# The front of a Mamba and mixture-of-experts layer on eight cores: another load order, convolution taps spread by a matmul, one half of dt in PSUM

## The edit

The loads are issued in another order, and the 512 KB of taps repeated on all partitions become one line of 4 KB: it lands in row 0 of a tile that VectorE has cleared, and a matmul of full height against a tile of ones spreads it to all partitions, in PSUM. The 14 matmuls that kept TensorE busy at the start (`WARM = 14`) become 6, with pairs of them put elsewhere. ScalarE loads its activation table before the first weights arrive. On VectorE the statistics of the own x come after the scaled tap weights, and the bias product ahead of the normalisation. The own x is transposed ahead of the b and dt projections, and ScalarE's one-hot copy and small weight scalings move ahead of the tanh of u. In the dt stage the order of the halves changes, dt of half 1 and dt*u of half 1 are written to PSUM, and ScalarE copies the latter to SBUF, after VectorE's first product, where it copied from SBUF to PSUM. The running sum takes a tile of zeros as its second operand. The diff, without the declarations:

```diff
--- before.py
+++ after.py
@@ -102,7 +101,7 @@
 
         fw = sb("fw", first_n)
         rw = sb("rw", rest_n)
-        convk = sb("convk", taps * inner)
+        gates = sb("gates", W)
         trow = sb("trow", 2 * inner + 2 * T)
         cbias = sb("cbias", inner, rows=taps + 1)
         hi_dt = sb("hi_dt", H)
@@ -159,6 +158,7 @@
         hc = sb("hc", HC * SW[0])
 
 
+        tap_row, tap_ones = gates[:, 0:taps * inner], c_rest[:, 0:P]
         u_plain = hs[:, 0:T + HALO]
         u_conv = hc[:, 0:T]
         wplain = hc[:, T:T + P]
@@ -168,7 +168,7 @@
             return [sb(f"{name}{j}", per_token * tokens[j]) for j in range(SUBS)]
 
         ysb = [trow[:, H * AT[j]:H * AT[j] + SW[j]] for j in range(SUBS)]
-        g = [convk[:, H * AT[j]:H * AT[j] + SW[j]] for j in range(SUBS)]
+        g = [gates[:, H * AT[j]:H * AT[j] + SW[j]] for j in range(SUBS)]
         r, x1, xn1T, acc = (two(n, 1) for n in ("r", "x1", "xn1T", "acc"))
         xc, fin = r, acc
         lg, order, lex, comb = (two(n, n_exp, ST) for n in ("lg", "order", "lex", "comb"))
...
@@ -316,6 +317,10 @@
 
             return half(sq1, h) if c == BEFORE else half(GU[OWN], h)
 
+        def dt_at(c, h):
+
+            return half(GA, 1) if c == BEFORE and h == 1 else half(dt, h)
+
         def u_before_tanh(c, h):
             return u_conv if c == BEFORE and h == 0 else half(GU[c], h)
 
...
@@ -348,10 +353,11 @@
         @block.sync
         def _(sp):
             sp.dma_start(tiles(xt[0][:, :]), x_c[0]).then_inc(x_loaded[0], 16)
+            sp.wait_ge(row_cleared, 1)
+            sp.dma_start(tap_row[0:1, :], tap_line).then_inc(line_loaded, 16)
+            sp.dma_start(trow[0:taps + 1, :], tap_rows).then_inc(rows_loaded, 16)
+            sp.dma_start(fw[:, :], first_w).then_inc(first_loaded, 16)
             sp.dma_start(tiles(xt[1][:, :]), x_c[1]).then_inc(x_loaded[1], 16)
-            sp.dma_start(fw[:, :], first_w).then_inc(first_loaded, 16)
-            sp.dma_start(convk[:, :], tap_cols).then_inc(cols_loaded, 16)
-            sp.dma_start(trow[0:taps + 1, :], tap_rows).then_inc(rows_loaded, 16)
             sp.dma_start(rw[:, :], rest_w).then_inc(rest_loaded, 16)
             for c in range(2):
 
...
@@ -410,7 +416,6 @@
             gp.memset(act_const[:, 0:1], o1)
             gp.memset(act_const[:, 1:2], o2)
             gp.memset(act_const[:, 2:3], ln_hi)
-            gp.memset(no_carry[:, :], 0.0)
             gp.memset(u_plain[:, T:T + HALO], 0.0)
             gp.memset(xnT[BEFORE][:, T:T + HALO], 0.0)
             gp.memset(halves(later[:, :])[:, :, 0:1], 0.0).then_inc(zeroed, 1)
@@ -425,7 +430,7 @@
             halo.then_inc(halo_ready, 1)
 
             pool.wait_ge(rest_loaded, 16)
-            gp.tensor_scalar(rest("w_rcb"), rest("w_rcb"), 0.5, 1.0, ALU.mult, ALU.mult).then_inc(w_ready, 1)
+            pool.wait_ge(conv_done, 1)
             gp.tensor_scalar(rest("wout"), rest("wout"), 0.25, 1.0, ALU.mult, ALU.mult)
             gp.tensor_scalar(half_bz[:, :], rest("bias_z"), 0.5, 1.0, ALU.mult, ALU.mult)
             pool.wait_ge(first_loaded, 16)
...
@@ -549,6 +554,8 @@
                 act.wait_ge(xnT_done, c + 1)
                 ac.activation(xnT_tokens(c), XT[c][:, :], ACT.Copy).then_inc(xnT_taken, 1)
 
+            act.wait_ge(warm_ready, 1)
+            ac.activation(no_carry[:, :], zeros[:, 0:H], ACT.Tanh).then_inc(table_loaded, 1)
             act.wait_ge(first_loaded, 16)
             ac.activation(wplain[:, :], first("win", 0, P), ACT.Copy, scale=first("nscale")).then_inc(wplain_ready, 1)
             take_xnT(BEFORE)
@@ -561,25 +568,28 @@
 
             act.wait_ge(rest_loaded, 16)
             ac.activation(rest("a_log"), rest("a_log"), ACT.Exp).then_inc(a_exp, 1)
+            ac.activation(rest("w_rcb"), rest("w_rcb"), ACT.Copy, scale=0.5).then_inc(w_ready, 1)
+            ac.activation(onehot[:, :].rearrange("p (s m) -> p s m", s=states),
+                          rest("pick").unsqueeze(2).to_broadcast([P, states, P]), ACT.Copy).then_inc(onehot_ready, 1)
+            act.wait_ge(a_exp, 1)
+            ac.activation(rest("a_log"), rest("a_log"), ACT.Copy, scale=-1.0).then_inc(a_ready, 1)
             for h in range(H):
                 u_half(BEFORE, h)
             take_xnT(OWN)
-            act.wait_ge(a_exp, 1)
-            ac.activation(rest("a_log"), rest("a_log"), ACT.Copy, scale=-1.0).then_inc(a_ready, 1)
-            ac.activation(onehot[:, :].rearrange("p (s m) -> p s m", s=states),
-                          rest("pick").unsqueeze(2).to_broadcast([P, states, P]), ACT.Copy).then_inc(onehot_ready, 1)
             projections(BEFORE)
             bound_dt(BEFORE, 0)
             exp_dt(BEFORE, 0)
             bound_dt(BEFORE, 1)
+            squares_dt(BEFORE, 0)
             exp_dt(BEFORE, 1)
-            for h in range(H):
-                squares_dt(BEFORE, h)
+            squares_dt(BEFORE, 1)
             act.wait_ge(a_ready, 1)
-
-            def dtu_to_psum():
-                act.wait_ge(dtu_ready, 1)
-                ac.activation(DTU1, half(dtu[BEFORE], 1), ACT.Copy).then_inc(dtu_second, 1)
+            act.wait_ge(xnT_taken, 2)
+
+            def dtu_to_sbuf():
+                act.wait_ge(dtu_second, 1)
+                act.wait_ge(db_vector, 1)
+                ac.activation(half(dtu[BEFORE], 1), DTU1, ACT.Copy).then_inc(dtu_ready, 1)
 
             for s in range(states):
 
@@ -591,7 +601,7 @@
                                          scale=rest("a_log", h * states + s, 1))
                 last.then_inc(reach_done, 1)
                 if s == 0:
-                    dtu_to_psum()
+                    dtu_to_sbuf()
                 for at, piece in OWN_PIECES:
                     if s == at:
                         piece()
...
@@ -646,6 +656,7 @@
                 if n == states:
                     act.wait_ge(last_open, 1)
                 if n < 2:
+                    act.wait_ge(table_loaded, 1)
                     ac.activation(halves(flat_decay(n))[:, :, 0:1], no_carry[:, :].unsqueeze(2), ACT.Copy)
                 m = n - SAVE
                 if 0 <= m < states:
...
@@ -721,14 +732,20 @@
                        start=True, stop=True).then_inc(dtx_done, 1)
 
             pe.wait_ge(warm_ready, 1)
-            keep_clock(WARM, half(Y, 1))
+            keep_clock(6, half(Y, 1))
+            pe.wait_ge(line_loaded, 16)
+            pe.wait_ge(ones_ready, 1)
+            for k in range(0, taps * inner, T):
+                last = mm(HT[:, k:k + T], tap_ones, tap_row[:, k:k + T], start=True, stop=True)
+            last.then_inc(taps_spread, 1)
             transpose_x(BEFORE)
+            keep_clock(2, half(Y, 1))
             project_u_plain()
             project_u(BEFORE, 1)
+            keep_clock(2, half(Y, 1))
             transpose_x(OWN)
+            project_rcb(BEFORE)
             keep_clock(2, half(Y, 1))
-            project_rcb(BEFORE)
-            keep_clock(4, half(Y, 1))
             project_dt(BEFORE)
             for h in range(H):
                 project_u(OWN, h)
...
@@ -912,10 +929,10 @@
             def dt_of(c, h):
                 dve.wait_ge(dt_half, H * c + h + 1)
                 dve.wait_ge(e_square, 2 * (H * c + h) + 2)
-                ve.scalar_tensor_tensor(half(dt, h), half(sq2, h), k2, square_of(c, h), ALU.add, ALU.mult).then_inc(dt_ready, 1)
-
-
-            for c in range(2):
+                ve.scalar_tensor_tensor(dt_at(c, h), half(sq2, h), k2, square_of(c, h), ALU.add, ALU.mult).then_inc(dt_ready, 1)
+
+
+            def stats_x(c):
                 dve.wait_ge(x_loaded[c], 16)
                 stats("x", c, TT, lambda t: tile(xt[c], t))
 
...
@@ -923,15 +940,23 @@
                 dve.wait_ge(rstd_done["x"], c + 1)
                 normalize("x", c, TT, lambda t: tile(xn[c], t), lambda t: tile(xt[c], t), TT, xn_ready)
 
-            normalize_x(BEFORE)
-            dve.wait_ge(cols_loaded, 16)
-            for k in range(taps):
-                last = ve.scalar_tensor_tensor(wu[:, k * inner:(k + 1) * inner], first("win", 0, inner), first("nscale"),
-                                               convk[:, k * inner:(k + 1) * inner], ALU.mult, ALU.mult)
-            last.then_inc(wu_ready, 1)
+            def tap_weights(k):
+                return ve.scalar_tensor_tensor(wu[:, k * inner:(k + 1) * inner], HT[:, k * inner:(k + 1) * inner],
+                                               first("nscale"), first("win", 0, inner), ALU.mult, ALU.mult)
+
+            ve.memset(tap_row, 0.0).then_inc(row_cleared, 1)
+            ve.memset(tap_ones, 1.0).then_inc(ones_ready, 1)
+            stats_x(BEFORE)
             dve.wait_ge(rows_loaded, 16)
             ve.tensor_tensor(cbias[0:taps + 1, :], trow[0:taps + 1, 0:inner], trow[0:taps + 1, inner:2 * inner],
                              ALU.mult).then_inc(cbias_ready, 1)
+            normalize_x(BEFORE)
+            dve.wait_ge(taps_spread, 1)
+            dve.wait_ge(first_loaded, 16)
```

(30 more changed lines are left out.)

## The computation

```python
x = x + layernorm(mamba(layernorm(x)))
x = x + layernorm(moe(layernorm(x)))          # 8 experts, the best 2 by a softmax gate

def mamba(x):                                  # 128 channels in, 256 inner, 16 states
    xn = x * rsqrt(mean(x * x) + 1e-6) * norm_scale
    u, z = split(xn @ in_proj_w + in_proj_b)
    u = silu(causal_depthwise_conv(u, conv_kernel) + conv_bias)       # 4 taps
    dt = (u @ dt_in_w + dt_in_b) @ dt_out_w + dt_out_b + dt_bias      # rank 64
    dt = clip(softplus(dt), 0.001, 0.1)
    b, c = tanh(u @ b_proj_w + b_proj_b), tanh(u @ c_proj_w + c_proj_b)
    a = -exp(a_log)
    h[t] = exp(dt[t] * a) * h[t - 1] + dt[t] * u[t] * b[t]            # per channel and state
    y[t] = sum over states of h[t] * c[t], + u[t] * d
    return x + (y * silu(z)) @ out_proj_w + out_proj_b

def moe(x):
    return sum over experts e of combine[:, e] * (relu(x @ W1[e]) @ W2[e])
```

## The kernel as it stood

| What | Value |
|---|---|
| time, median of 3 runs | 171.46 us |
| time of the profiled execution | 171.73 us |
| span of that execution on the page; on core 7, which the trace rows show | 169.1 us; 169.4 us |
| busy: PE, DVE, ACT, POOL | 117.7, 133.6, 93.5, 90.8 us |
| chain that ended last: PE, issue, DVE, ACT, DMA | 32%, 21%, 20%, 18%, 4% of the span |
| granted clock of TensorE, mean per core | 0.759 to 0.775 |

### Profiler output for the unedited kernel

The page is one execution under the profiler, slowest core; times in us unless marked ns, Lnnn a source line. Parts: engine busy times, 40 slices in busy tenths (PEclk is TensorE's granted clock), DMA queues, the critical chain, the costliest instruction groups (busy, mean ns, idle before and its releaser), DMA issues.

```text
span 169.1 us, 2624 instructions; the slowest of 8 cores (167.4 to 169.4 us)
## 1 busy us (share of the span) xinstructions
PE 117.7 (70%) x508; PEld 71.5 (42%) x508; DVE 133.6 (79%) x295; ACT 93.5 (55%) x221; POOL 90.8 (54%) x94
## 2 busy tenths in 40 slices
PE   5749999972791004017677677895798989999970
PEld 2224433320220001005456446675356667778970
DVE  0843633979987899999999999999999895755742
ACT  0053489366899997775647745559206823333320
POOL 4454030159999969999977789100349200110082
PEclk9975999998555555555555555569999999999998
DMA  3930004999956950610000000000000000000002
GB/s 108 209 142 0 0 3 62 272 324 283 327 242 139 382 225 0 203 47 0 0 0 0 2 0 0 4 2 0 0 2 2 4 0 2 0 4 0 0 2 62
DMA packets 3849, 12.91 MB, mean 76 GB/s; under 512 B 341, under 2 KB 1877, under 8 KB 2810
## 3 DMA queue, kind: packets, MB, share of 16 engines
q1 hardware_dynamic: 3834, 12.75, 24.8%
HBM read 12.43 MB, written 0.33 MB: 75 GB/s over the span
## 4 chain that ended last, share of the span: by engine, by line
PE 32%; issue 21%; DVE 20%; ACT 18%; DMA 4%; DVEq 1%; ACTq 1%; SPq 1%; POOLq 0%; POOL 0%
PE Y L674 8%; PE G L831 8%; PE HT L819 7%; DVE hs L1016 6%; DVE hc L1026 5%; DMA fw<-first_w 4%; ACT Y L590 4%; PE G L703 3%; ACT G L590 2%; DVE early L948 1%; DVE db L999 1%; ACT CB L590 1%; PE G L743 1%; PE G L692 1%; ACT e_x L509 1%
## 5 line engine op out<-in xcount | busy, mean ns | idle before, releaser
L674 PE MATMUL Y<-fw,hc 128*128 128x128 f32 x128 | 29.4, 379 | 14.1 <-DVE hc L1026 14.0
L674 PEld LDWEIGHTS Y<-fw,hc 128*128 128x128 f32 x128 | 21.9, 199 | 24.6 <-issue 23.9
L474 POOL TENSOR_TENSOR db<-dtu,b_bc 128x768 f32<-128x768 f32 x16 | 29.1, 1852 | 4.3 <-DVE hs L1016 3.9
L455 POOL TENSOR_TENSOR db<-dtu,b_bc 128x1024 f32<-128x1024 f32 x8 | 19.6, 2452 | 3.4 <-DVE dtu L961 1.8
L831 PE MATMUL G<-w_sb,hT 128*128 128x128 f32 x128 | 17.4, 279 | 0.3 <-ACT hT L625 0.3
L819 PE MATMUL HT<-xn1T,w_sb 128*128 128x384 f32 (+1 forms) x64 | 16.9, 386 | 0.0
L831 PEld LDWEIGHTS G<-w_sb,hT 128*128 128x128 f32 x128 | 15.7, 191 | 1.0 <-issue 0.4
L387 POOL TENSOR_SCALAR rs_r<-mv_r 128x3 f32<-128x3 f32 (+1 forms) x2 | 0.6, 282 | 28.8 <-DVE mv_r L863 28.8
L452 POOL TENSOR_TENSOR db<-dtu,b_bc 128x512 f32<-128x512 f32 x8 | 10.2, 1274 | 8.4 <-DMA b_bc<-b_rows 8.4
L629 ACT ACTIVATE hT<-HT 128x384 f32<-128x384 f32 x16 | 7.7, 489 | 11.9 <-PE HT L819 11.9
L1016 DVE TENSOR_TENSOR_SCAN hs<-HT,db 128x770 f32<-128x770 f32 x8 | 14.0, 1754 | 0.0
(11 more groups left out here) (174 smaller groups left out, 258.6 us busy)
## 6 DMA issues: line engine op xcount, KB each, us to landing
b_bc<-b_rows SPq DMA_DIRECT2D x6, 1024.0 KB, 9.1
b_bc<-b_rows SPq DMA_DIRECT2D x4, 512.0 KB, 6.2
w_sb<-w SPq DMA_DIRECT2D x2, 1024.0 KB, 19.2
rw<-rest_w SPq DMA_DIRECT2D x1, 513.5 KB, 8.6
convk<-tap_cols SPq DMA_DIRECT2D x1, 512.0 KB, 8.1
fw<-first_w SPq DMA_DIRECT2D x1, 327.0 KB, 7.0
xt<-x_before SPq DMA_DIRECT2D x1, 256.0 KB, 3.1
xt<-x_own SPq DMA_DIRECT2D x1, 256.0 KB, 4.2
```

What stands on the lines that cost most here:

```text
L455: last = gp.tensor_tensor(halves(big(db, s)), halves(dtu[BEFORE][:, :]), b_bc[:, s * T:(s + 1) * T].unsqueeze(1).to_broadcast([P, H, T]), ...
L474: gp.tensor_tensor(halves(flat_db(n))[:, :, 1:], of_sub(dtu[OWN], j), part(b_bc[:, s * T:(s + 1) * T], j).unsqueeze(1).to_broadcast([P, H, ...
L674: return mm(dst, src, first("ident"), start=start, stop=stop, is_transpose=True)
```

## Measured

The kernel now needs 2.7% less time.

The changed kernel is faster: ratio 0.9734 of the time before, 95% interval 0.9685 to 0.9784. Of 171.8 us that is 4.6 us; the three executions that the ratio rests on took 167.1 to 167.8 us. In the other three, the profiled one among them, some cores ran at a lower clock throughout (here cores 2 and 3, at 0.70) and the kernel took 172.8 to 173.3 us, so the profile is read without these two cores, on core 7 as before the change.

What follows compares the result with a forecast made beforehand. The prediction took the latency of a serial chain in the first 37 us, not any engine's throughput, as the bound. Its terms, 2.8 + 0.5 + 0.3 + 0.4 = 4.0 us saved, gave 167.4 us, range 165.4 to 169.3.

Steps and rivals of the forecast that it cites:

- The waiting: Tap passes: without the 512 KB load ahead of them they start near 11 us instead of 13.87, 2.8 us sooner.
- The clock: Tap passes: 5.25 us at a lowered clock, 3.70 in the later copy; fewer gaps give back about 0.5 us.
- The table load: ScalarE's 1.28 us load leaves the path to the transposed x; plain projection starts about 0.9 us sooner, ends near 11.
- The one-hot copy ahead of the rank read: ScalarE: this copy no longer stands ahead of the rank read at 23.26 us, worth some 0.3 us.
- The dt stage: Second stage: dt*u directly in PSUM and earlier squaring give VectorE 1 to 2 us; GpSimd gains little; counted 0.4 us.
- The way to a slower kernel: Shorter warm-up keeps TensorE's clock low through all projections, ScalarE's new wait stalls the state loop: about 172.5 us; slower 0.05.

## Afterwards

### Why the predicted time was right, and which of its terms were not

The forecast was 167.4 us (165.4 to 169.3), 4.0 us less than before; the kernel became 4.6 us faster (ratio 0.9734, interval 0.9685 to 0.9784).

**The main cause.** The load of 512 KB of repeated taps held up the tap passes, the eight long matmuls that fold the convolution into the projection of u and that every later stage waits for. With this load, the old order of the loads and of VectorE's work around it and the old warm-up put back in the changed kernel, it took 0.9948 of the time before: 3.7 of the 4.6 us were gone. It costs in two ways. One is the late start: with the load put back and filler matmuls that kept the passes at 3.60 to 3.67 us on every core, the kernel took 0.9876, 2.4 us more than the changed one; a part of this is the fillers' own, as on the slowest core they held the passes up to 14.71 us. The other is TensorE's clock: fillers in the idle time of the kernel before, and nothing else, brought it to 0.9848, 2.6 us less, though a smaller setting, which left 0.79 us open ahead of the plain projection, won nothing (0.997). The shares do not add up to the whole, as the slowest of eight cores counts. The median core (the middle of the spans of all cores in the executions counted) went from 168.2 to 164.2 us, and stood at 166.3 with the load put back, at 165.8 with the fillers added to that, and at 167.2 in the kernel before with fillers alone: for it the load is about half of the gain, and the rest of the 3.7 us falls to single cores that start late or lose their clock. The old orders went back together with the taps, so their own part is not told apart.

**The waiting, forecast 2.8 us.** Right in where the wait would go: the scaling of the tap weights was said to follow the normalisation at about 8.5 us, with the passes at about 11 us; they came at 8.24 and 10.55 us, the passes on core 7 3.3 us sooner. But the sum hid a piece of clock in this term. A plain projection that starts 0.9 us sooner than at 10.54 us and takes its old 2.04 us ends at 11.7 us, not near 11; it took 1.10 us, and the passes followed it without a gap, with the weights ready at 9.90 us. By an estimate from these rows, 0.9 of the 3.3 us are the shorter projection, and 2.4 us the wait.

**The clock, forecast 0.5 us.** This term was mis-sized, by a factor of three on core 7: the passes took 3.60 us instead of 5.25, 1.65 us less, and the shorter projection of the term above adds 0.9. The forecast had 5.25 and 3.70 us and took a third of the difference, because it expected the clock to recover only in part. The granted clock was 1.00 up to 31 us on the six cores. The Trainium skill, "TensorE: Matmul & The Clock Gate", section "What's actually happening", puts it as "the default state is throttled, and activity releases the throttle"; the traces agree in part, with 1.10 us of plain projection where the engine had been idle for 0.41 us and 2.04 us on core 7 of before, where it had been idle for 1.43 us. Idle time alone does not settle it: another core of before kept full clock behind the same 1.43 us, and with the dt stage and ScalarE's part put back three cores ran the projection to rank, b and c in 3.36 to 3.65 us instead of 1.95, one of them behind 0.31 us of idle time and 14.1 busy us out of 14.9.

**A loss that the forecast did not have.** The passes with their bias matmuls end 4.98 us sooner (15.19 instead of 20.17), but the second silu of u only 4.32 us (17.33 instead of 21.65). VectorE is still in the convolution of the other half and in the normalising of the own x, and the product of the first half starts only at 16.05 us, behind them. So 0.66 us of what TensorE won is not passed on.

**The table load, said to start the plain projection 0.9 us sooner.** Only partly this. The projection did start 0.9 us sooner on core 7 (9.61 instead of 10.54), but the first weights alone landed 0.69 us sooner (7.53 instead of 8.22), with the taps gone from the loads and the own x behind them. With the table loaded behind the first weights again (and ScalarE's other moves and the dt stage as before) the cores started the projection at 9.28 to 10.23 us, against 9.40 to 9.94 in the changed kernel. It cost nothing on the four cores where the weights landed by 6.9 us, as TensorE was still at the transposes; on the four where they landed at 7.6 to 7.9 us ScalarE's copy started 0.28 to 0.65 us behind the transposes instead of about 0.1.

**The one-hot copy ahead of the rank read, 0.3 us.** The wait is shown, its worth in time is not. The rank read, ScalarE's copy of the rank-64 part, came 0.36 to 0.37 us behind the end of its projection on every core before and comes about 0.10 us behind it now, waiting for TensorE and not for ScalarE's own work; with ScalarE's part put back it was 0.24 us on core 7. On core 7 this 0.26 us is used up at once, as the projection now ends 1.50 us behind the second silu of u instead of 1.25.

**The dt stage, counted as 0.4 us.** Direction right, size half. VectorE's first product came 1.9 us sooner against the rank read, within the 1 to 2 us that were said, and GpSimd's first full product 0.6 us later, as the copy that it needs now waits for VectorE. From the first rank read to the one for the own tokens, in the state loop, it is 20.8 us on the six cores after instead of 21.6 to 21.7 us before, and with the dt stage put back alone the kernel took 168.40 us, 0.9 us more by the ratio.

**The way to a slower kernel**, a shorter warm-up that leaves the clock low, did not come about: the spreading matmuls took the place of the fillers (4.70 to 7.15 us), and the granted clock stayed at 1.00.

So the time was right partly by luck: on core 7, from whose rows the forecast was made, 3.32 us of earlier start, 1.65 of clock, -0.66 of the new limit and 0.88 of the dt stage make 5.2 us, where the forecast had 2.8, 0.5, 0.3 and 0.4. Three terms were too small, a loss was missing, and core 7 was the slowest core of before in the profile and so won more than the rest: the time fell by 4.6 us, the median core by 4.0.

### What to carry to other kernels

Where one engine's first long work waits for a load, look at the granted clock of that work as well as at the length of the wait, and price the clock from two copies of the same matmuls in the trace. When the slowest of several cores is the metric, compare the start of a step on all cores: a step tied to a late load differs from core to core, and the sum falls to the worst one. Before adding fillers check that the gap before the first real matmul is bridged too; fillers that start at a lowered clock hold back what they were meant to speed up.

### What the runs showed of the hardware

- The same program and nearly the same idle times gave full clock on some cores and half on others: in the kernel before four of eight cores ran the plain projection in 1.10 to 1.32 us and four in 2.04 to 2.05 us, behind 1.09 to 1.43 us of idle time in the first group and 1.06 to 1.43 in the second. With the 512 KB load put back in the changed kernel six ran the passes in 3.67 us, one in 4.00 and one in 5.37 us.
- Work without a long gap did not protect the clock: with the dt stage and ScalarE's part put back, TensorE on core 0 had been at full clock and busy for 14.1 of 14.9 us, stood idle for 0.31 us, and then ran four matmuls in 3.65 us at a clock of 0.54; core 7, idle for the same 0.31 us, took 1.96 us.
- VectorE and GpSimd held each other up in the running sum with two SBUF operands, and the one that started second was the one that stretched. In the kernel before the sum started 0.19 us behind GpSimd's product and took 2.15 us; with fillers alone it started 0.06 us ahead and took 1.23 us, and GpSimd's product took 2.22 us instead of 1.27. With one operand in PSUM, and a bf16 tile of zeros as the other, both took their short times (1.22 and 1.27 us); no run tells these two apart for the running sum, but VectorE's product of one operand in PSUM with one of float32 in SBUF took 0.68 us beside a GpSimd product after the change, as it did alone (0.69). The Trainium skill says as much in "SBUF — State Buffer", section "Who interferes with whom": a VectorE instruction with two SBUF inputs contends with a GpSimd instruction that reads SBUF. The traces agree.
